# A four-layer graph network in one launch: leaky step of the third layer on ScalarE with four predicated choices, second layer divided at its PSUM evacuation, new orders at the seams

**Profile.** One profiled execution on the slowest core, in us unless ns is written; L12 is line 12 of the kernel. 1 busy time (PEld: TensorE's weight loads), 2 busy tenths in 40 slices (PEclk: granted clock), 3 DMA queues, 4 the chain that ended last, 5 costly groups with the idle time before them and its releaser, 6 DMA issues.

```text
span 984.9 us, 20770 instructions
## 1 busy us (share of the span) xinstructions
PE 859.3 (87%) x6148; PEld 671.8 (68%) x6148; DVE 805.4 (82%) x2348; ACT 753.0 (76%) x1685; POOL 652.9 (66%) x1012
## 2 busy tenths in 40 slices
PE   3799999999898987499997988998999999868887
PEld 1566667677666665378786767776777776757786
DVE  2688888888888876599995589999999999868884
ACT  1788889999888985699998576566666666289995
POOL 2125556546455555999998776777687687359995
PEclk9999999999999999799999899999999999979999
DMA  9776667777666561343441211121131130001112
GB/s 162 100 109 98 98 101 122 117 129 114 97 97 98 87 86 23 49 71 54 66 65 24 43 22 22 23 44 23 22 44 22 23 44 0 2 0 34 33 44 65
DMA packets 56894, 61.00 MB, mean 62 GB/s; under 512 B 3024, under 2 KB 44112, under 8 KB 56784
## 3 DMA queue, kind: packets, MB, share of 16 engines
q1 hardware_dynamic: 31440, 34.52, 21.0%
q0 software_dynamic: 25344, 25.17, 18.3%
HBM read 55.48 MB, written 4.19 MB: 61 GB/s over the span
## 4 chain that ended last, share of the span: by engine, by line
PE 58%; DVE 15%; issue 12%; ACT 9%; POOL 4%; DMA 2%; DVEq 0%; SPq 0%; ACTq 0%; POOLq 0%
PE gat_psO L1027 9%; PE att_psT L526 8%; PE kinds_psO L1328 6%; PE kinds_psS L1295 5%; PE kinds_psS L1297 5%; PE kinds_psS L1296 4%; DVE att_score L318 4%; PE gat_psT L984 3%; PE att_psO L542 3%; PE att_psS L511 2%; DVE kinds_not_first L1179 2%; DVE kinds_chosen L1147 2%; PE gat_psR L1000 2%; ACT att_prob L437 2%; PE gat_psW L1005 2%
## 5 line engine op out<-in xcount | busy, mean ns | idle before, releaser
L437 ACT ACTIVATE att_prob<-att_score,att_low 128x512 f32<-128x512 f32 x256 | 182.5, 717 | 37.7 <-DVE att_low L318 37.7
L318 DVE CUSTOM_DVE_ANT_0 att_score<-att_psS,att_away 128x512 f32<-128x512 f32 x256 | 167.7, 679 | 28.0 <-PE att_psS L511 16.3
L526 PE MATMUL att_psT<-all_kept,att_prob 128*128 128x128 f32 x1024 | 147.2, 276 | 9.7 <-DVE att_probT L328 7.8
L526 PEld LDWEIGHTS att_psT<-all_kept,att_prob 128*128 128x128 f32 x1024 | 121.0, 142 | 49.6 <-ACT att_prob L437 23.0
L1147 DVE COPY_PREDICATED kinds_chosen<-kinds_is_kind,kinds_psS 128x256 f32<-128x256 uint16 x384 | 136.5, 440 | 17.0 <-PE kinds_psS L1297 15.7
L446 ACT ACTIVATE att_probT<-att_psT 128x512 f32<-128x512 f32 x192 | 109.0, 586 | 9.6 <-PE att_psT L526 9.3
L1295 PE MATMUL kinds_psS<-kinds_hhi,kinds_ahi 128*128 128x512 f32 x256 | 115.9, 453 | 0.0
L511 PE MATMUL att_psS<-att_ks,att_qs 96*128 96x512 f32 x256 | 97.5, 455 | 20.5 <-issue 12.5
L1195 ACT ACTIVATE kinds_chosen<-kinds_psS 128x512 f32<-128x512 f32 x64 | 38.3, 598 | 83.8 <-PE kinds_psS L1301 83.8
L1297 PE MATMUL kinds_psS<-kinds_hhi,kinds_alo 128*128 128x512 f32 x256 | 101.7, 397 | 0.0
L1296 PE MATMUL kinds_psS<-kinds_hlo,kinds_ahi 128*128 128x512 f32 x256 | 100.5, 393 | 0.0
(11 more groups left out here) (135 smaller groups left out, 2204.7 us busy)
## 6 DMA issues: line engine op xcount, KB each, us to landing
all_adj<-in_adj POOLq DMA_DIRECT2D x48, 512.0 KB, 5.7
att_qs<-att_qhi SPq DMA_DIRECT2D x32, 256.0 KB, 6.9
att_ks<-att_khi SPq DMA_DIRECT2D x32, 256.0 KB, 7.4
all_x<-in_x SPq DMA_DIRECT2D x16, 256.0 KB, 9.4
att_qs<-att_qlo SPq DMA_DIRECT2D x16, 256.0 KB, 8.7
att_ks<-att_klo SPq DMA_DIRECT2D x16, 256.0 KB, 9.5
out<-all_x SPq DMA_DIRECT2D x16, 256.0 KB, 2.3
all_first<-in_first SPq DMA_DIRECT2D x1, 322.5 KB, 3.2
```

The costliest lines, as they stand in the source:

```text
L318: nc.vector.tensor_tensor_reduce(score[:, hd, :], psS[:, hd, :], away[:, b.par, nt * NODES:(nt + 1) * NODES], 1.0, FAR, ALU.add, ALU.min, ...
L437: nc.scalar.activation(prob[:, g % 2, hd, :], score[:, hd, :], ACT.Exp, bias=low[:, g % 2, hd:hd + 1], scale=-1.0, accum_out=total[:, b.pa ...
L526: last = nc.tensor.transpose(psT[:, hd % 2, mt, :], prob[:, g % 2, hd, mt * P:(mt + 1) * P], c["ident"])
```

**Starting point.**

| | before |
|---|---|
| time, median of 3 | 986.36 us (985.34 to 987.87) |
| the profiled execution: its own time, its span | 986.73 us, 984.9 us |
| TensorE matmul busy | 859.3 us (87%) |
| VectorE busy | 805.4 us (82%) |
| ScalarE busy | 753.0 us (76%) |
| GpSimd busy | 652.9 us (66%) |
| mean granted TensorE clock | 0.974 |

**Task.**

```python
h = maximum(layernorm(x), 0);  x = x + attention_4_heads(h, adj)       # layer 1, softmax over masked scores, output layernorm
h = maximum(layernorm(x), 0);  x = x + gat(h, adj)                     # layer 2
h = maximum(layernorm(x), 0);  x = x + kinds(h, adj)                   # layer 3
h = maximum(layernorm(x), 0);  x = x + gat_over_rows(h, adj)           # layer 4, softmax over axis 1

def gat(h, adj, W, a):
    Wh = h @ W
    e = leaky(Wh @ a1 [:, None] + Wh @ a2 [None, :], 0.2)
    att = softmax(where(adj > 0, e, -9e15), axis=2)
    return elu(att @ Wh)

def kinds(h, adj, a0, a1, a2, a3, bias):
    e_i = leaky((h * a_i) @ h.T)                  # four 512 x 512 products
    alpha = -max_float
    alpha = where(adj == 1, e_0, alpha); ... ; alpha = where(adj == 4, e_3, alpha)
    return sigmoid(alpha) @ h + bias
```

**Change tried.**

- Third layer: the chosen scores start from a buffer that ScalarE fills with -2^100, and VectorE lays all four products over it. The mask product on TensorE and its mask are gone; the kind masks are made in two halves of a batch, after the choices. The leaky step is a Prelu on ScalarE, followed by the Sigmoid in place.
- Second layer: the exponentials are transposed undivided, one step earlier. VectorE divides the weighted sum by the sums as it takes it out of PSUM into `val`, GpSimd takes the negative part, and TensorE's next weighted sum waits for `val` instead of for the ELU.
- The orders of the instructions inside the steps of all four layers, and the interleaving at the seams, are new.

The core of the diff:

```diff
@@ second and fourth layer (graph_attention) @@
-    TURN = 4
-    WEIGH = 4 if last_layer else 5
+    TURN = 3
+    WEIGH = 4
...
+        def negatives(n):                       # on_pool, second layer only
+            pool.wait_ge(s["val_ready"], 4 * n + 4)
+            if n >= 1:
+                pool.wait_ge(s["expneg_ready"], n)
+            nc.gpsimd.tensor_scalar(neg[:], val[:], 0.0, 1.0, ALU.min, ALU.mult).then_inc(s["neg_ready"], 1)
...
-            if b3:
+            if b3 and last_layer:
                 scale(b3.n)
...
+        def divided(n):                         # on_dve, second layer only
+            dve.wait_ge(s["rtotal_ready"], n + 1)
+            dve.wait_ge(s["pv_done"], n + 1)
+            if n >= 1:
+                dve.wait_ge(s["elu_ready"], n)
+            for t in range(TILES):
+                cols = slice(t * DIM, (t + 1) * DIM)
+                nc.vector.tensor_scalar(val[:, cols], psO[n % BANKS][:, cols], rtotal[:, n % 2, t:t + 1], None,
+                                        ALU.mult).then_inc(s["val_ready"], 1)
...
@@ order of on_act's step in both layers @@
             if b2:
                 rises(b2.n, 1)
             if b2:
-                peaks(b2.n)
+                rises(b2.n, 2)
             if turn:
                 evacuate(turn.n, 0)
+            if b2:
+                peaks(b2.n)
             if b1:
                 rectify(b1.n)
+            if b2:
+                rises(b2.n, 3)
...
@@ transpose_probs, weighed on_pe @@
-                pe.wait_ge(s["prob_ready"], 4 * n + t + 1)
+                pe.wait_ge(s["exp_ready"], 4 * n + t + 1)
...
-                pe.wait_ge(s["elu_ready"], n - BANKS + 1)
+                pe.wait_ge(*((s["elu_ready"], n - BANKS + 1) if last_layer else (s["val_ready"], 4 * n)))
@@ third layer (layer2), on_dve @@
+        def kinds_of(b, half):
+            if b.n == 0 and half == 0:
+                nc.vector.memset(minus_big[:], -BIG).then_inc(s["big_ready"], 1)
+            cols = slice(half * 2 * NODES, (half + 1) * 2 * NODES)
+            code = codes[:, bass.ds((b.n * TILES + 2 * half) * NODES, 2 * NODES)]
+            dve.wait_ge(s["adjT_ready"], 4 * b.n + 2 * half + 2)
+            if b.n >= 1:
+                dve.wait_ge(s["score_taken"], 8 * (4 * (b.n - 1) + 2 * half + 2))
+            for kind in range(1, KINDS + 1):
+                last = nc.vector.tensor_scalar(is_kind[:, kind - 1, cols], code, float(kind), None, ALU.is_equal)
+            last.then_inc(s["kinds_ready"], 1)
...
-            for kind in range(2, KINDS + 1):
+            for kind in range(1, KINDS + 1):
                 for i in range(2):
...
-                    nc.vector.copy_predicated(chosen[:, t % 2, halves[i]], is_kind[:, kind - 2, cols[i]],
+                    nc.vector.copy_predicated(chosen[:, t % 2, halves[i]], is_kind[:, kind - 1, cols[i]],
                                               psS[kind - 1][:, halves[i]]).then_inc(s["score_taken"], 1)
-            dve.wait_ge(s["score_taken"], 6 * u + 6)
...
-            nc.vector.scalar_tensor_tensor(out=leaky[:, t % 2, :], in0=chosen[:, t % 2, :], scalar=SLOPE,
-                                           in1=chosen[:, t % 2, :], op0=ALU.mult,
-                                           op1=ALU.max).then_inc(s["leaky_ready"], 1)
...
@@ its order: layernorm sums, choose 0 to 3, x update, masks (before: sums, choose 0, x update, choose 1 to 3, masks) @@
@@ on_act @@
-            nc.scalar.activation(chosen[:, t % 2, :], psS[0][:], ACT.Copy).then_inc(s["first_taken"], 1)
+            nc.scalar.activation(chosen[:, t % 2, :], minus_big[:], ACT.Copy).then_inc(s["filled"], 1)
...
+            nc.scalar.activation(alpha[:, b.par, t, :], chosen[:, t % 2, :], ACT.Prelu, alpha=SLOPE
+                                 ).then_inc(s["leaky_ready"], 1)
+
+        def gates(b, t):
+            act.wait_ge(s["leaky_ready"], 4 * b.n + t + 1)
+            nc.scalar.activation(alpha[:, b.par, t, :], alpha[:, b.par, t, :], ACT.Sigmoid
                                  ).then_inc(s["alpha_ready"], 1)
...
@@ on_pe, products @@
-                last = nc.tensor.matmul(psS[kd][:], alo[:, b.par, kd, cols], hi, start=False, stop=kd > 0)
-                if kd == 0:
-
-                    pe.wait_ge(s["not_first_ready"], b.n + 1)
-                    last = nc.tensor.matmul(psS[kd][:], c["ident_bf"][:],
-                                            not_first[:, b.par, t * NODES:(t + 1) * NODES], start=False, stop=True)
+                last = nc.tensor.matmul(psS[kd][:], alo[:, b.par, kd, cols], hi, start=False, stop=True)
...
@@ steps_in_order, TensorE around the end of the second layer @@
-            + [(1, t) for t in range(3, BATCH + 3)]
-            + [(2, 1), (1, BATCH + 3), (1, BATCH + 4)]
+            + [(1, t) for t in range(3, BATCH + 2)]
+            + [(1, BATCH + 2, (3,)), (2, 1), (1, BATCH + 2, (4,)), (1, BATCH + 3)]
```

More of the change, by code:

```diff
@@ L269, in step @@
             b0, _, _, b3, b4 = found
+            if b4:
+                if b4.n == 0:
+                    pool.wait_ge(rows_got, 16)
+                post.on_pool(nc, pool, b4, s["yn_ready"], b4.n)
+            if b0:
+                if b0.n == 0:
+                    load_adj(b0)
+            if b0 and b0.n >= 1:
+                load_adj(b0)
             if b3:
@@ L374, in step @@
             masked_scores(b2, 0, 2)
+            masked_scores(b2, 0, 3)
+            masked_scores(b2, 1, 0)
             if b3 and b3.n < BATCH - 1:
                 reciprocals(b3)
-            masked_scores(b2, 0, 3)
+            masked_scores(b2, 1, 1)
+            masked_scores(b2, 1, 2)
+            evacuate(b2, 0, 1)
+            if b1:
+                low_half(b1, "q", qhi, qlo, w["bqs"][:, 0:1])
+            masked_scores(b2, 1, 3)
+            if b3:
+                divided(b3)
+            masked_scores(b2, 2, 0)
+            masked_scores(b2, 2, 1)
+            evacuate(b2, 1, 1)
+            if b1:
+                low_half(b1, "k", khi, klo, w["bk"][:, 0:1])
+            masked_scores(b2, 2, 2)
+            if b1:
+                mask(b1)
             if b0:
@@ L380, in step @@
                 norm.moments_of(nc, dve, x_tiles(X, b0), b0)
[L381 to L393, removed]
-            if b3:
-                divided(b3)
             masked_scores(b2, 2, 3)
+            evacuate(b2, 2, 1)
+            masked_scores(b2, 3, 0)
+            masked_scores(b2, 3, 1)
             if b1:
                 values(b1)
[L399 to L402, removed]
             if b0:
                 norm.aggregates(nc, dve, b0)
-            masked_scores(b2, 3, 1)
             masked_scores(b2, 3, 2)
+            masked_scores(b2, 3, 3)
             if b3:
                 outputs(b3)
+            evacuate(b2, 3, 1)
             if b3:
@@ L617, in step @@
             transpose_probs(b2, 2, 1)
+            scores(b2, 3, 2)
+            scores(b2, 3, 3)
+            transpose_probs(b2, 2, 2)
             weigh(b2, 0, (0, 1))
[L619 to L621 removed]
             transpose_probs(b2, 2, 3)
@@ L749, in step @@
                                ).then_inc(adj_got[b0.par], 16)
+            if done:
+                update(done)
+            if last and not last_layer:
+                negatives(last.n)
             if b0:
@@ L844, in step @@
                 summits(b2.n)
+            if last:
+                negatives(last.n) if last_layer else divided(last.n)
+            if turn:
+                evacuate(turn.n, 1)
             if b0:
@@ L859, in step @@
                 mask(b1)
+            if turn:
+                evacuate(turn.n, 3)
+            if due_sum:
+                reciprocals(due_sum.n)
             if last:
                 elus(last.n)
-            if turn:
-                evacuate(turn.n, 3)
         return lambda t, stages=None: step(found_at(t, LAGS, stages))
@@ L1065, in layer2 @@
     chosen = k.sb("chosen", [P, 2, NODES])
-    leaky = k.sb("leaky", [P, 2, NODES])
+    minus_big = k.sb("minus_big", [P, NODES])
     k.at(151.5)
@@ L1105, in step @@
                                ).then_inc(adj_got[b0.par], 16)
+            if b0:
+                norm.on_pool(nc, pool, b0, s["h_new_ready"], b0.n - 1)
+            if b1:
+                for kd in range(KINDS if b1.n >= 1 else 0):
+                    u = 4 * b1.n + kd
+                    pool.wait_ge(s["alo_ready"], u)
+                    if kd == 0:
+                        pool.wait_ge(s["hT_ready"], b1.n + 1)
+                    nc.gpsimd.tensor_scalar(haT[:], hT[:], w["a"][:, kd:kd + 1], 1.0, ALU.mult,
+                                            ALU.mult).then_inc(s["haT_ready"], 1)
+                    pool.wait_ge(s["haT_ready"], u - 3)
+                    pool.wait_ge(s["ahi_ready"], u + 1)
+                    nc.gpsimd.tensor_tensor(alo[:, b1.par, kd, :], haT[:],
+                                            ahi[:, b1.par, kd, :].bitcast(F32),
```

(125 more changed lines are left out.)

151 lines of the change are left out of this document (53 added, 98 removed).

**Outcome.** Run time went down by 3.2%.

| | before | after |
|---|---|---|
| time, median of 4 | 985.85 us | 954.73 us (953.57 to 955.66) |
| ratio after / before | | 0.9681, 95% interval 0.966 to 0.9702 |
| the profiled execution: its own span | 984.9 us | 953.9 us |
| TensorE matmul, VectorE, ScalarE, GpSimd busy | 859, 805, 753, 653 us | 843, 814, 786, 623 us |

The account below looks back on a forecast made before the run. VectorE and TensorE together were taken to bound the third layer. Its -26 us and the second layer's -4 us, with 0 for the new orders, took 986.4 to 956 us, 8 in 10 between 944 and 969.

Parts of the forecast that it names:

- VectorE and TensorE bound the third layer together, 94.2 and 93.4 of 100 us busy: Third layer before the change: VectorE and TensorE both set the pace, while ScalarE is busy only 65.3 of 100 us.
- the 18.9 us of the prediction: Third layer before the change: time per batch, taken from nine batches in 170 us.
- VectorE's work falls from 17.8 to 15.6 us a batch, and new waits eat part of it: Third layer: about -2.2 us of VectorE work; with some new waits, 1.7 us a batch gained, -26 us over 15 to 16.
- Its own terms: Third layer, VectorE per batch: loses leaky step 4.2 us and not-first mask 1.8; gains predicated halves 2.8 and masks 0.9.
- TensorE loses the mask product and the wait for the mask: Third layer: TensorE loses four mask products and its mask wait, 2.9 us a batch, of which some was overlapped.
- ScalarE has room for four Prelu steps of 0.7 us, and Prelu and Sigmoid may share a table: Third layer: ScalarE gains four Prelu steps a batch and still has room; table sharing is suggested but not proved for Sigmoid.
- the rival of eight table loads a batch: Third layer: unshared Prelu and Sigmoid tables cost 1.28 us a load, ScalarE about 25 us a batch; any slower result 0.05.
- The second layer gains 0.3 us a batch, -4 us: Second layer: GpSimd loses four 0.69 us scalings, regains one pass; transposes start earlier; ScalarE, TensorE and VectorE are nearly as full.
- The first layer's and the seams' orders are worth 0, within 4 us: First layer and seams: the new instruction orders change the time by 0, within 4 us either way.

**Why the prediction was right in its sum and wrong in two layers.**

The main cause of the 31 us (985.85 to 954.73 us, ratio 0.9681) is VectorE's relief in the third layer. With the third layer's change alone the kernel took 0.9712 of the time before (0.965 to 0.9775), about 28 us less, and its trace has the third layer 30.3 us shorter. With only the leaky step returned to VectorE the changed kernel took 994.9 us, 40 us more; in its trace the third layer alone is 40.8 us longer, with VectorE 99.0 of 100 us busy. The prediction was 956 us and the range 944 to 969.

- *VectorE and TensorE bound the third layer together, 94.2 and 93.4 of 100 us busy.* Right. After the change they are at 99.8 and 96.8, and the step is 16.95 us instead of 18.7 (the masks before started at 649.77, 668.45 and 687.25 us; the 18.9 us of the prediction, 170 us over nine batches, is a little high). Predicted was 1.7 us a batch and -26 us; the traces show about 1.75 us and -26.2 us from the second layer's last weighted sum to the third's.
- *VectorE's work falls from 17.8 to 15.6 us a batch, and new waits eat part of it.* Both halves were wrong and cancelled, which is luck. (Its own terms add up to -2.3 us, not -2.2.) The masks were forecast 0.9 us dearer and came to 4.3 us (43.4 / 10), 2.4 us dearer than the 1.9 us of before, so the work falls to only 16.9 us. A forecast idle of over 1 us did not come: VectorE's idle before its predicated copies fell from 7.9 us in nine batches to 0.2 us in ten. The eight added copies cost 2.5 us (111.0 / 10 against 76.7 / 9), close to the 2.8 us forecast. The 0.9 us was right for masks that nothing disturbs: with the leaky step back on VectorE the eight passes took 2.8 us. The other 1.5 us is time in which passes stand still while GpSimd adds a tile (masks from 672.37 to 676.63 us, addition from 672.65 to 674.13 us; shortest pass 364 ns, median 415 ns, longest 1525 ns). The cut into halves adds at most 0.7 us: four whole passes, with one of them still standing still (longest 1598 ns), took 3.57 us.
- *TensorE loses the mask product and the wait for the mask.* It did. What this is worth by itself is not shown: with it gone, the leaky step back on VectorE and the eight added copies kept, the kernel took 994.9 us, 1% more than before, but VectorE has more work there than in the kernel before. It was needed for the full gain: TensorE's work before, 93.4 of 100 us at a step of 18.7 us, is 17.5 us a batch (an estimate), more than the new step of 16.95 us.
- *ScalarE has room for four Prelu steps of 0.7 us, and Prelu and Sigmoid may share a table.* Right, and the rival of eight table loads a batch, at about 1085 us, did not come: 0.63 us each, ScalarE at 83.5 us of 100, and in the third layer's steady part ScalarE's lines hold no table load between them. The Trainium skill (ScalarE: Activation LUTs, Table sets: the hidden batching unit) says that cheap functions, relu and copy among them, are in every table set. The trace agrees for the Copy that stands between Prelu and Sigmoid here, and it shows the same of Prelu beside Sigmoid.
- *The second layer gains 0.3 us a batch, -4 us.* This step failed, and with the wrong sign: 9.44 us a step instead of 8.73, +2.4 us with the seam. The step counted what left GpSimd (its scalings, 2.7 us a batch, did go) and put nothing on VectorE, which now has no idle time left there (69.49 of 70 us busy; 64.27 before). VectorE's division takes 1.11 us a batch where its negative part took 0.67 us. GpSimd's update of `x` now falls upon VectorE's sum of 128x4, which stands still for 2.07 us where it took 0.27 us; before, the update fell upon another small step, which took 1.25 us. Putting the update ahead of the DMA issue, nothing else, cut the sum to 1.18 us, the step to 8.54 us and the time to 947.5 us. The negative part takes 1.93 us on GpSimd instead of the 0.69 us assumed; how much of the step that costs was not tried. The seam in front gave 7.8 us back, 31.8 us between the layers' sums instead of 39.6.
- *The first layer's and the seams' orders are worth 0, within 4 us.* Failed for the first layer: its last weighted sum comes 8.0 us sooner, and with the first layer's old orders alone put back the time was 967.0 us against 954.7. The old order held VectorE for 1.8 us a batch in front of the low half of the keys, on ScalarE's high half; that wait is gone, but others grew, and which moved instruction pays stays open.

So the forecast of 30 us was met by -26 in the third layer, where the engines were named rightly and two errors in VectorE's sum cancelled, and by luck elsewhere: -8 in the first layer, forecast as 0, covered the second layer's +2.4, forecast as -4.

**What to carry to other kernels.**

Where two engines are both about 94% busy, moving a step off one can pay only as far as the other has room or is relieved too; work out the new load of both, and expect the idle between them to shrink as well as to grow. Count an engine's busy time only after looking for instructions that take many times what their size asks: a tiny VectorE operation beside a long GpSimd one can stand still and be shown as busy. When GpSimd's order is changed, see which VectorE operation runs at that moment.

**What the runs showed of the hardware that was not expected.**

- VectorE's sum of two SBUF tensors of 128x4 lasted 2.07 us while GpSimd issued a DMA (0.85 us) and added 128x512 (1.29 us), and 1.18 us with the DMA issue moved behind; in both timelines it ended within 0.03 us of the addition. The Trainium skill (SBUF — State Buffer, SBUF: two separate sides) describes this as an exclusive lock on a port pair which VectorE and GpSimd share; the trace agrees for this operation, and shows that the wait also spans the DMA issue.
- GpSimd's minimum of a 128x512 float32 tile with a constant took 1.92 to 1.95 us in all 16 batches; its multiplication of a tile of the same size in the kernel before took 0.69 us in the median.
- A predicated copy of 128x256 is listed with 0.44 us, but 32 in a row took 11.09 us, 0.35 us each.
- Making a mask from 1,024 columns of bfloat16 codes took 0.415 us in the median, and from 2,048 columns 0.686 us. Instructions in a row overlap: eight halves took 2.76 us, 0.35 us each, where three whole ones took 1.88 us, 0.63 us each. So two halves cost about a tenth more than one whole.
